# Edge search in the attention stage: POOL waits for each indirect gather to land before it issues the next

## The edit

After each gather of both kinds POOL waits on the gather's own semaphore until this gather has landed (16 for each gather, counted over the strips that use the buffer), and adds one to a semaphore that nobody waits for. The gathers, their data, buffers and places in the steps are the same, as are VectorE's waits.

```diff
@@ gather_firsts
         for j in cols:
             self.nc.gpsimd.indirect_dma_start(out=self.got0[s][:, j, :], out_offset=None, in_=self.first_dram,
                                               in_offset=bass.IndirectOffsetOnAxis(ap=self.i0[s][:, j:j + 1], axis=0)).then_inc(self.S[f"first{s}"], 16)
+            pool.wait_ge(self.S[f"first{s}"], at[0] * (PPS * 16) + 16 * (j + 1))
+            pool.sem_inc(self.S["passed"], 1)
@@ gather_blocks
         for j in cols:
             self.nc.gpsimd.indirect_dma_start(out=self.got1[s][:, j, :], out_offset=None, in_=self.blocks,
                                               in_offset=bass.IndirectOffsetOnAxis(ap=self.i1[s][:, j:j + 1], axis=0)).then_inc(self.S[f"block{s}"], 16)
+            pool.wait_ge(self.S[f"block{s}"], at[0] * (PPS * 16) + 16 * (j + 1))
+            pool.sem_inc(self.S["passed"], 1)
```

## The computation

```python
x = x + _L0_conv_ref(_ln_c(x), ...)     # window attention, 8 x 8 windows, 8 heads of 16
t = t + _L0_ffn_ref(_ln_t(t), ...)      # half of the tokens, FFN 128 -> 512 -> 128
x = x + _L1_conv_ref(_ln_c(x), L1_conv_w)
t = t + _L1_ffn_ref(_ln_t(t), ..., L1_ffn_edge_index)
# in _L1_ffn_ref: per destination node a softmax over its edges
e_max = jax.ops.segment_max(e, dst, num_segments=M)
denom = jax.ops.segment_sum(ee, dst, num_segments=M)
agg = jax.ops.segment_sum(msg, dst, num_segments=M)
```

## Where the time went without the edit

| | |
|---|---|
| median of 3 runs | 13297.53 us (13295.08 to 13299.86) |
| profiled execution | 13290.64 us, span 13288.8 us |
| busy: PE / DVE / ACT / POOL | 6692.3 / 6073.8 / 3170.5 / 6240.8 us |
| attention, 1200 to 1600 us: PE / DVE / ACT / POOL busy of 400 us | 311.90 / 351.05 / 216.57 / 160.72 |
| granted clock of PE in that stretch | 0.86 |
| gathers of `first` (L1514), of `dst` (L1523) | 392 each, 1037 and 1011 ns mean on POOL |

### Its profile

How to read it: one execution, slowest core, us unless ns; L and a number is a source line. 1 busy time by engine, 2 the same in 40 slices (tenths; PEclk the granted TensorE clock), 3 DMA queues, 4 the chain that set the end, 5 groups by cost and what they waited for, 6 DMA issues and landing times. The chain is left out here.

```text
span 13288.8 us, 151554 instructions
## 1 busy us (share of the span) xinstructions
PE 6692.3 (50%) x41197; PEld 4860.2 (37%) x41197; DVE 6073.8 (46%) x19367; ACT 3170.5 (24%) x7662; POOL 6240.8 (47%) x6399
## 2 busy tenths in 40 slices
PE   0116777777759985553444444444444444444200
PEld 0114666666646655552223222322322232222100
DVE  9897888888865553331111111111111111111388
ACT  0104555555523331111111111111111111111133
POOL 0003333333411115556655665665566566656576
PEclk9657888888879997665555555555555555555555
DMA  0001111111121113331111111111111111111255
GB/s 18 0 0 51 30 30 30 28 28 29 30 70 48 47 48 86 89 85 35 35 39 39 35 35 41 37 35 35 44 35 35 41 38 35 35 44 35 96 218 217
DMA packets 566855, 659.32 MB, mean 50 GB/s; under 512 B 249824, under 2 KB 437838, under 8 KB 561870
## 3 DMA queue, kind: packets, MB, share of 16 engines
q1 hardware_dynamic: 383502, 576.73, 13.3%
q0 software_dynamic: 183104, 80.22, 5.8%
HBM read 345.12 MB, written 313.71 MB: 50 GB/s over the span
## 5 line engine op out<-in xcount | busy, mean ns | idle before, releaser
L1752 POOL DMA_INDIRECT gr_rec<-rec,gr_idx x4096 | 3889.8, 950 | 2548.7 <-issue 1427.9
L1796 PE MATMUL gr_p_y<-gr_w,gr_hT 128*112 128x128 f32 x7168 | 1823.5, 365 | 2360.8 <-issue 2331.8
L1926 DVE TENSOR_TENSOR gr_y<-gr_p_y,gr_b 112x512 f32<-112x512 f32 x448 | 304.2, 690 | 5222.7 <-remote 4873.7
L1796 PEld LDWEIGHTS gr_p_y<-gr_w,gr_hT 128*112 128x112 f32 x7168 | 1377.4, 241 | 2775.7 <-issue 2733.5
L1784 PE MATMUL gr_p_h<-gr_tT,gr_w 128*128 128x448 f32 (+1 forms) x2048 | 1070.9, 664 | 1267.6 <-ACT gr_hT L1829 813.2
L549 POOL TENSOR_TENSOR at_sq<-at_qk 128x256 f32<-128x256 f32 x392 | 256.2, 653 | 2406.7 <-ACT at_qk L591 2402.5
L1819 ACT ACTIVATE gr_ee<-gr_dd 128x512 f32<-128x512 f32 x64 | 40.4, 631 | 5330.2 <-DVE gr_dd L1906 5330.2
L1784 PEld LDWEIGHTS gr_p_h<-gr_tT,gr_w 128*128 128x128 f32 x2048 | 493.2, 247 | 1865.2 <-ACT gr_hT L1829 926.1
L1829 ACT ACTIVATE gr_hT<-gr_p_h,gr_b 128x448 f32<-128x448 f32 (+1 forms) x1024 | 578.3, 589 | 333.6 <-PE gr_p_h L1784 183.2
L2043 POOL DMA_INDIRECT cb_a<-scan,cb_idx x392 | 533.9, 1362 | 141.3 <-issue 114.0
L1329 POOL DMA_INDIRECT adst<-co_rec,co_idx x448 | 430.1, 960 | 171.2 <-issue 121.4
(11 more groups left out here) (360 smaller groups left out, 13928.5 us busy)
## 6 DMA issues: line engine op xcount, KB each, us to landing
y<-gr_y SPq DMA_DIRECT2D x64, 1568.0 KB
cb_y<-y SPq DMA_DIRECT2D x28, 3584.0 KB
gr_rec<-rec,gr_idx POOLq DMA_INDIRECT x4096
scan<-gr_out SPq DMA_DIRECT2D x64, 768.0 KB
at_xs<-in_x_win SPq DMA_DIRECT2D x56, 448.0 KB, 3.8
x<-at_x SPq DMA_DIRECT2D x56, 448.0 KB, 4.3
ff_x<-x SPq DMA_DIRECT2D x56, 448.0 KB, 3.3
x<-ff_x SPq DMA_DIRECT2D x784, 32.0 KB
```

The costliest lines, as they stand in the source:

```text
L1752: nc.gpsimd.indirect_dma_start(out=rec[s][:, j, :], out_offset=None, in_=rec_dram, in_offset=bass.IndirectOffsetOnAxis(ap=idx[s][:, j:j + ...
L1796: mm = nc.tensor.matmul(bank[:, x, :], hT[h][:, 2 * x + k, W * (r - 4 * h):W * (r - 4 * h + 1)], w2[:, 2 * x + k, :], start=k == 0, stop=k ...
```

## Forecast, written ahead of the run

POOL was to become the attention stage's limit: 58 us a strip instead of 47.1, 10.9 more, times 56 strips +600 us, shaded to +570, giving 13,870 us, range 13,560 to 14,150.

## Measured

The kernel now needs 3.6% more time.

With the waits the kernel takes 13774.48 us (median, 13766.53 to 13777.55), against 13298.13 us for the kernel before on the same chip: 476 us more, ratio 1.0356 (95% interval 1.0344 to 1.0367). The profiled execution has a span of 13779.6 us.

A forecast was written before the change was run, and what follows sets the result against it.

The forecast's parts named there:

- the pair without gathers: Attention stage: the one pair of a strip's seven that issues no gathers, put at about 5 us, estimated from 4.46.
- The sum: POOL's strip in the attention stage: two pairs of 11.1 us, four of 7.7, one of about 5: 58 us, 10.9 more.
- the plain sum: The 10.9 us more a strip in the attention stage, times 56 strips: +600 us, before shading.
- lowering it to +570: Shading of the attention stage's +600 us, since a landing can be shorter in a quieter stage.
- Nothing later gives the time back: Attention stage: TensorE, ScalarE and VectorE wait with at_sq behind the gathers, and the lost time is never recovered.
- the added time: Landings in POOL's order: 2.15 us more a gather, 30 us more a strip, over the 24 us of idle time.

## Looking back

### Why the prediction was right, and where a size was off

**The direction and the cause held.** The forecast was that POOL, which idled about 24 us a strip (seven pairs of windows, one pair a step) for at_qk, would become the limit of the attention stage once every gather's landing stands in its order, with TensorE, ScalarE and VectorE waiting behind at_sq, the squares that POOL computes ahead of a step's gathers and that TensorE needs for its next step. The stage went from 2637.2 to 3101.8 us, POOL's idle time for at_qk between 1600 and 3600 us from 1020.7 to 116.9 us, and TensorE now waits 451.4 us there for at_sq. The main cause of the 476 us is this: with one gather in flight, a step of three gathers holds POOL for 0.76 + 2 x 3.63 + 2.98 = 11.0 us and a step of two for 0.76 + 3.63 + 2.98 = 7.4 us (0.76 us is at_sq with its gap, 3.63 us a gather with another behind it, 2.98 us the last of a step), where a step took 6.7 us on average before; and at_sq, which all pairs need, is in the same queue. Two steps of 11.0, four of 7.4 and the step without gathers, measured at 3.9 us, make 55.4 us a strip, as measured: 55.5 us. TensorE's lower clock (0.76 granted, 0.86 before, from 1200 to 1600 us) therefore needs no share in the six steps with gathers, which POOL's own times fill; what it adds to the seventh, no run separates.

**It is the landings, not the instructions.** As many waits on a count already reached cost nothing (13335.33 us against 13322.32 us, ratio 1.0007, interval 0.9997 to 1.0016). A wait after only the last gather of each step, 6 of 14, cost nothing either (13313.86 us, ratio 0.9992): one landing a step fits into POOL's idle time, two or three one after the other do not.

**at_sq in the queue is not the only way it costs.** With the squares on ScalarE and all waits kept the kernel took 13621.27 us; POOL did only gathers, and the stage still took 52.0 us a strip: 13.3 us of issuing, 34.1 us of landings, and 5.0 us until the second search level had its indices. In the change itself VectorE's counts wait only 1.5 us a strip for late data, and the sum of POOL's steps leaves next to no room for them.

**The step that was mis-sized: a gather and the pair without gathers.** The sum took 3.45 us for each gather: 3.15 us to land, from a gather of the last stage, and 0.30 us to the next. Measured are 2.7 us to land (median), then about 0.7 us to the next gather but only 0.2 us to an at_sq. Eight gathers a strip so took 3.63 us on average (+1.4 us a strip) and the six ahead of an at_sq 2.98 us (-2.8 us). The two errors are of opposite sign, so that 3.45 us lay closer to the mean of all fourteen, 3.35 us, than to either kind; that is luck. The pair without gathers was put at 5 us and took 3.9 (-1.1 us). That makes 58.0 - 2.5 = 55.5 us a strip, the measured length. The forecast of 13,870 us was therefore 96 us high; the plain sum, +600 us, was further off, and lowering it to +570 for a shorter landing was right in kind and too small.

The Trainium skill, page DMA: Bandwidth & Descriptors, section Anatomy of one DMA — SWDGE (gpsimd) path, puts the fixed cost of one DMA issued by GpSimd at about 2.0 us, most of it completion. By that an estimate for the gather (32 KB) is 2.1 us; the trace has 2.7 us from issue to landing, and the measurement decides. The Trainium skill, page Perfetto Trace Analysis, section DMA Instruction — SWDGE (GPSIMD), says that the profile ends such an instruction when the last descriptor is written and not when the data have moved. The trace agrees: 0.94 us for the instruction, 2.7 us to landing, which is why the row of before couldn't price a wait.

**"Nothing later gives the time back" was too strong.** Within a strip it is given back wherever POOL is free. Steps with waits grew by 6.6 us (0 to 2) and 3.3 us (4 to 6), and the free step returned 1.6 us: the 8.3 us. With the waits after the gathers of `first` alone steps 0 to 2 grew by 6.8 us and the rest gave 4.1 back, for 164 us in all; with those after `dst` alone it was 142 us. The two halves sum to 306 us, the whole costs 476 us: each half leaves the other half of the strip to recover in. The forecast also set the added time against POOL's idle time of a whole strip. The halves show that this is not the measure: with seven waits POOL's sum is 38 us (7 x 0.76, 23.5 for the gathers with waits, 7 x 1.3 for the others) of a strip of 47.1 us, and still each half costs 142 us or more. What counts is whether a step's own sum outlasts the step.

### What to carry to other kernels

An issue that doesn't wait looks cheap in the profile (1.0 us) and hides a latency nearly three times as long; when a wait is put behind each, price it at the landing plus the restart of the engine (here 2.7 us to land, 3.6 us on average from one gather to the next). Then compare the engine's new sum with the time of each step, not of the whole period: one landing in a step fitted and was free, two or three in a row did not and cost time, even where POOL's sum over the strip left 9 us to spare. Costs of parts don't add up in a pipeline with slack: here each half of the waits, tried alone, cost less than half of the whole (164 and 142 us of 476), since the untouched steps catch up.

### What the runs showed that was not expected

Taking work off POOL made the kernel slower. The kernel before with at_sq on ScalarE took 13793.49 us, 3.5% more, and putting a wait after every gather then made it faster, 13621.27 us. POOL, no longer held by at_sq, issued the seven gathers of a level in a row, mostly 1.25 us apart, and in its trace the other engines stall during such a row:

```profile
2668.99 0.61 PE L486 MATMUL at_p_qkv<-at_wqkv,at_xT 128*128 128x128 f32 x4
...
2669.85 0.94 POOL L1520 DMA_INDIRECT es_got<-dst,es_i  x1 [0.30 <-issue]
2670.50 0.60 ACT L616 ACTIVATE at_pT<-at_p_pT 128x512 f32<-128x512 f32 x1 [2.27 <-remote]
2671.10 0.94 POOL L1520 DMA_INDIRECT es_got<-dst,es_i  x1 [0.30 <-issue]
...
2672.64 0.42 DVE L697 TENSOR_SCALAR at_nm<-at_p_n 128x256 f32<-128x256 f32 x1 [2.60 <-remote]
...
2673.33 0.37 PE L511 MATMUL at_p_s<-at_kn,at_qn 32*64 32x128 f32 x1 [0.90 <-issue]
...
2674.82 0.37 ACT L584 ACTIVATE at_qk<-at_p_qkv,at_consts 128x128 f32<-128x128 f32 x1 [3.72 <-remote]
```

None of these four idle times has an instruction of the core as its releaser ("remote": the profile finds no instruction of the core behind the semaphore's update; "issue": it shows no wait at all). TensorE pauses 0.90 us between two matmuls of one group with no wait between them in the program, and ScalarE starts at_qk at 2674.82 us, although the records of the matmuls that it reads, at_p_qkv, end at 2669.60 us. The ends of matmuls are modelled, so the rows don't say whether the matmuls or their signal came late. The list of waits of this kernel between 1600 and 3600 us has six such rows, 692.5 us in all, the longest:

```profile
ACT at_oT L608 <- remote: 177.8, 35, 7.1
ACT at_pT L616 <- remote: 149.5, 59, 4.2
DVE at_nm L697 <- remote: 128.6, 45, 4.8
```

In the kernel before, with two or three gathers in a row, such rows sum to 39.8 us, and with a wait after every gather, the squares on POOL or on ScalarE, there is none. The waits on landings are all that differs between 13793.49 and 13621.27 us, so rows of gathers in flight are tied to the stalls by a run and not only by their time. How they stall the other engines stays open. It is not the traffic for instructions alone: between 1100 and 3600 us its queue moved 161 packets before, 241 with the squares on ScalarE, and 260 with the waits added, where there is no stall of this kind. TensorE's granted clock, 0.75 between 1200 and 1600 us against 0.86 before, may have lengthened the steps too; that was not tried. The steps in which the gathers of `dst` are issued and the one before the next strip took 11.8 and 11.9 us on average there, against 8.3 and 8.1 us before.
